# Half of a softmax's subtraction of the maximum made by an accumulating transfer

## The edit

From round 12 on, VectorE writes the negated maximum to a buffer of its own, `less_max` (128 x 128). POOL issues a transfer that adds it to the upper half of the scores (keys 8 to 15), reading `less_max` eight times; VectorE adds it to the lower half. The exponential waits for both, and the next negation waits for the transfer that reads `less_max`.

```diff
--- before.py
+++ after.py
@@ -62,6 +62,7 @@
 PROJECT_AT, XT_AT = 1, 3
 NORMALISE = {0: (0,), 1: (1,), 2: (2, 3)}
 LAG = 2
+SUB_FROM = 12
 Q4 = P // 4
 START_EXPERTS = (FFN_AT - 1, 2)
 MOST = 4
@@ -191,6 +192,7 @@
         ysb = spare[:, 4 * D + NXS * RW:4 * D + NXS * RW + NYS * D].rearrange("p (s c) -> p s c", c=D)
         rden = part(N)
         top_late = part(SZ // 2)
+        less_max = part(N)
         wq = sb("wq", [P, NI * NR * C])
         ident = sb("ident", [P, P])
         perm = sb("perm", [P, P])
@@ -298,7 +300,7 @@
         ready["xsT"], ready["y"] = xsT_ready, y_ready
         vw_ready = sem("vw_ready")
 
-        prod_ready, added = sems("prod_ready", "added")
+        prod_ready, added, max_ready, subtracted = sems("prod_ready", "added", "max_ready", "subtracted")
         s_ready, exp_ready, ev_ready, sum_ready, f_ready = sems("s_ready", "exp_ready", "ev_ready", "sum_ready", "f_ready")
         part_full, part_ready = sems("part_full", "part_ready")
 
@@ -531,6 +533,12 @@
                 pool.wait_ge(prod_ready, n + 1)
                 pool.dma_start(triple(n)[:, e_at(n), :], Bb[:, :], accum_op=ALU.add).then_inc(added, 16)
 
+            def subtract_half(n):
+
+                pool.wait_ge(max_ready, n - SUB_FROM + 1)
+                s = triple(n)[:, e_at(n), SZ // 2:].rearrange("p (g n) -> p g n", n=N)
+                pool.dma_start(s, less_max.unsqueeze(1).broadcast_to([P, H // 2, N]), accum_op=ALU.add).then_inc(subtracted, 16)
+
             pool.wait_ge(route_ready, 1)
             pool.wait_ge(xhat_ready, NG // 2)
             for t in range(SCATTER_FIRST):
@@ -540,6 +548,8 @@
             for n in range(NS):
                 if n < NS - DVE_ADDS:
                     add_score(n + DVE_ADDS)
+                if SUB_FROM <= n + 2 < NS:
+                    subtract_half(n + 2)
                 for t in itertools.islice(later, SCATTERS[n] if n < len(SCATTERS) else 0):
                     if t == TH:
                         pool.wait_ge(route_ready, 2)
@@ -686,6 +696,8 @@
 
             def exp(n):
                 act.wait_ge(s_ready, n + 1)
+                if n >= SUB_FROM:
+                    act.wait_ge(subtracted, 16 * (n - SUB_FROM + 1))
                 act.activation(triple(n)[:, e_at(n), :], triple(n)[:, e_at(n), :], ACT.Exp, scale=SCALE).then_inc(exp_ready, 1)
 
             def evac_xsT(k):
@@ -1242,6 +1254,19 @@
                 dve.tensor_tensor(s.rearrange("p (g n) -> p g n", g=H), s.rearrange("p (g n) -> p g n", g=H),
                                   top[:, 0:N].unsqueeze(1).broadcast_to([P, H, N]), ALU.subtract).then_inc(s_ready, 1)
 
+            def negate(n, before):
+
+                dve.wait_ge(dve_own, before)
+                if n > SUB_FROM:
+                    dve.wait_ge(subtracted, 16 * (n - SUB_FROM))
+                dve.tensor_scalar(less_max, top_late[:, 0:N], -1.0, None, ALU.mult).then_inc(max_ready, 1)
+
+            def subtract_rest(n):
+
+                s = triple(n)[:, e_at(n), 0:SZ // 2].rearrange("p (g n) -> p g n", n=N)
+                dve.wait_ge(max_ready, n - SUB_FROM + 1)
+                dve.tensor_tensor(s, s, less_max.unsqueeze(1).broadcast_to([P, H // 2, N]), ALU.add).then_inc(s_ready, 1)
+
             def exp_v(n, d):
 
                 m, p0 = n % NQ // 2, HP * (n % 2)
@@ -1345,10 +1370,15 @@
                     result(n - 1, weighed)
                 if up:
                     halved = halve(n + 2, SZ // 16, halved)
+                    if n + 2 >= SUB_FROM:
+                        negate(n + 2, halved)
                 if n + 1 < NS:
                     exp_v(n + 1, 0)
                 if up:
-                    subtract(n + 2, halved)
+                    if n + 2 >= SUB_FROM:
+                        subtract_rest(n + 2)
+                    else:
+                        subtract(n + 2, halved)
                 if n + 1 < NS:
                     exp_v(n + 1, 1)
             for _ in range(PRODUCTS):
```

## The program it belongs to

```python
xn = _layernorm(x)
# attention: 16 heads of 2 values, per token group
scores = q @ k.swapaxes(-2, -1) * scale
attn = jax.nn.softmax(scores, axis=-1)
o = (attn @ v).swapaxes(1, 2).reshape(B, S, dim)
s = (o * w.reshape(B, S, dim)) @ w_out
# experts, for the gate
y = jnp.einsum('te,etd->td', onehot, ys)
g = _silu(alpha * y + (1.0 - alpha) * feats)
x = x + s * g
```

## Where the time went without the edit

| what | value |
|---|---|
| median of three runs | 622.73 us (620.71 to 622.82) |
| profiled execution, its own time | 616.64 us |
| its span | 614.8 us |
| busy: VectorE (DVE) / TensorE (PE) / ScalarE (ACT) / POOL | 90% / 78% / 57% / 50% |
| 428 to 487 us: DVE / PE / ACT busy, of 59 us | 59.00 / 53.25 / 34.93 us |
| 487 to 546 us: DVE / PE / ACT busy, of 59 us | 59.00 / 54.74 / 38.18 us |
| software queue of POOL's transfers, 369 to 546 us | 46.9% of 16 DMA engines |

### One profiled run, no edit

How to read it: one execution, slowest core, us unless ns; L and a number is a source line. 1 busy time by engine, 2 the same in 40 slices (tenths; PEclk the granted TensorE clock), 3 DMA queues, 4 the chain that set the end, 5 groups by cost and what they waited for, 6 DMA issues and landing times.

```text
span 614.8 us, 17882 instructions
## 1 busy us (share of the span) xinstructions
PE 477.1 (78%) x7079; PEld 363.0 (59%) x7079; DVE 555.1 (90%) x717; ACT 349.9 (57%) x839; POOL 309.5 (50%) x250
## 2 busy tenths in 40 slices
PE   1757668187976977989968999899898999878514
PEld 1446566065755755776756777667676787655214
DVE  6997899999999798889999999899999999999603
ACT  2666355266653643869644667696565767556530
POOL 3477888788678468222442442224425224474820
PEclk9997758699997998999988899999998999999656
DMA  9998925558569757654697586546866866883997
GB/s 252 271 328 302 320 98 192 127 136 182 112 145 215 156 125 160 131 116 100 136 214 158 118 167 134 120 99 142 157 143 131 170 129 123 167 164 46 248 202 145
DMA packets 87713, 101.20 MB, mean 165 GB/s; under 512 B 6544, under 2 KB 70608, under 8 KB 83792
## 3 DMA queue, kind: packets, MB, share of 16 engines
q0 software_dynamic: 23888, 47.34, 41.2%
q1 hardware_dynamic: 63648, 52.68, 31.0%
q10 hardware_dynamic: 96, 0.03, 0.0%
HBM read 45.34 MB, written 28.47 MB: 120 GB/s over the span
## 4 chain that ended last, share of the span: by engine, by line
DVE 49%; PE 18%; issue 11%; DMA 10%; SPq 4%; POOL 3%; ACT 3%; DVEq 0%; ACTq 0%; POOLq 0%
DVE EXY L1254 9%; DVE Bb L1208 8%; DVE EXY L1200 7%; DVE EXY L1242 7%; DVE WW L1234 6%; PE part_ps L917 4%; DMA z_dram<-XH 3%; PE bank L808 3%; DVE EXY L1059 3%; PE bank L942 3%; PE bank L952 3%; DMA WW<-w_dram 3%; SPq L436 2%; DMA xnT<-z_dram 2%; DVE OO L1035 2%
## 5 line engine op out<-in xcount | busy, mean ns | idle before, releaser
L1254 DVE TENSOR_TENSOR EXY<-EXY,VW 128x2048 f32<-128x2048 f32 x64 | 145.8, 2281 | 13.6 <-ACT EXY L689 11.5
L917 PE MATMUL part_ps<-EXY,ident 32*32 32x384 f32 x4096 | 127.4, 523 | 24.8 <-DVE EXY L1254 18.8
L519 POOL DMA_INDIRECT z_dram<-XH x72 | 130.3, 1809 | 25.2 <-issue 19.4
L532 POOL DMA_DIRECT2D EXY<-Bb x29 | 27.0, 929 | 200.4 <-DVE Bb L1208 200.4
L513 POOL DMA_INDIRECT xs_dram<-XH,slot x64 | 104.0, 1624 | 19.5 <-issue 19.5
L917 PEld LDWEIGHTS part_ps<-EXY,ident 32*32 32x32 f32 x4096 | 69.7, 106 | 61.0 <-DVE EXY L1254 20.8
L702 ACT ACTIVATE WW<-bank,WW 128x128 f32<-128x128 f32 x288 | 82.8, 383 | 17.2 <-PE bank L942 17.2
L739 ACT ACTIVATE parts<-part_ps 128x1536 f32<-128x1536 f32 x32 | 46.5, 1453 | 78.7 <-PE part_ps L917 78.6
L942 PE MATMUL bank<-WW 128*128 128x128 f32 x576 | 81.6, 287 | 7.6 <-ACT WW L702 4.2
L952 PE MATMUL bank<-WW 128*128 x576 | 83.9, 290 | 0.1
L942 PEld LDWEIGHTS bank<-WW 128*128 128x128 f32 x576 | 75.3, 203 | 10.1 <-issue 5.9
(11 more groups left out here) (167 smaller groups left out, 632.4 us busy)
## 6 DMA issues: line engine op xcount, KB each, us to landing
EXY<-Bb POOLq DMA_DIRECT2D x29, 1024.0 KB, 7.9
WW<-w_dram SPq DMA_DIRECT2D x72, 258.0 KB, 3.1
xs_dram<-Bb POOLq DMA_DIRECT2D x6, 780.0 KB, 11.7
XH<-xs_dram SPq DMA_DIRECT2D x72, 65.0 KB, 2.4
EXY<-in_L_attn_x SPq DMA_DIRECT2D x8, 512.0 KB, 5.8
z_dram<-EXY SPq DMA_DIRECT2D x8, 512.0 KB, 8.2
out<-in_L_attn_x SPq DMA_DIRECT2D x8, 512.0 KB, 10.5
x_bg<-in_L_attn_x SPq DMA_DIRECT2D x6, 512.0 KB, 6.3
```

The source lines that it names most:

```text
L519: pool.indirect_dma_start(out=z_dram, in_=ysb[:, k % NYS, :], in_offset=None, out_offset=bass.IndirectOffsetOnAxis(ap=xs[:, k % NXS, D + 1 ...
L917: ins = pe.matmul(part_ps[cols, i, 0:3 * N], ident[rows, rows], triple(n)[rows, :, key * N:(key + 1) * N], start=(g == 0), stop=(g == H // ...
L1254: ins = dve.tensor_tensor(view(triple(n)[:, ev_at(n) + d, :]), view(triple(n)[:, e_at(n), :]), keys(VW[:, m, d, 0, p0:p0 + HP, :]), ALU.mult)
```

## Timing with the edit

Run time went up by 3.3%.

Before 621.72 us, after 643.26 us (medians of four runs); the ratio is 1.033, 95% interval 1.027 to 1.040. The change made the kernel slower by some 21 us. The rows of after are of an execution of 643.8 us, with a span of 642.0 us; those of before are of one of 616.64 us.

A forecast was written before the change was run, and what follows sets the result against it. The prediction took VectorE as busy without a gap, TensorE nearly as full and ScalarE working in order between them. A loss of 27 us against a gain of 17 gave plus 10: 633 us, 8 times in 10 between 610 and 658.

The forecast's parts named there:

- VectorE's saving of 0.85 us a round: VectorE's half subtraction (1.21 us) and negation (0.30 us) replace a 2.28 us subtraction, less the overlap of neighbours.
- all of it, 17 us: The gain on VectorE over 20 rounds, set in full against the 27 us that the transfers would cost.
- if VectorE alone set the pace: Condition on the 17 us gain; VectorE was seen busy without a gap between 428 and 546 us.
- ScalarE would wait for the transfer at the exponential: Scores whole at about 434 to 436 us, exponential at 431.32 us before; the wait holds back expert tiles and TensorE.
- the scatters would be late behind POOL's wait and 512 KB of queue: Expert outputs' scatters stand behind POOL's wait of some 4 us for the maximum and share the queue with 512 KB more.
- ScalarE's direct wait for a free output buffer: ScalarE already waits 9.8 us for scatters in twelve rounds; rounds with three or four tiles should wait 2 to 4 us longer.
- The loss of 27 us: Cost of the transfers through ScalarE's waits and late scatters: 1.5 us a round net of slack, over 18 rounds.

## Review

### Why the prediction was right in direction, and where it missed

The main cause of the slower time is POOL's order: the transfer is issued ahead of the iteration's scatters of expert outputs, which therefore land some 4 to 5 us later. With the transfers issued behind the scatters, and nothing else altered, the kernel took 617.6 us in place of 643.3 us (0.997 and 1.033 of the kernel before on the same chip). The late scatters hold back SyncE's loads of the next rows, these the weights behind them, and TensorE, nearly full, waits: 13.6 us for rows and weights between 250 and 470 us, against 5.9 us with the order mended. That the loss takes this path is read from the waits; no run separates it from the order itself. Slower was forecast, at 633 us in a range of 610 to 658 us; 643.3 us were measured.

- VectorE's saving of 0.85 us a round was nearly right: its busy time fell by 15.9 us in 20 rounds. That all of it, 17 us, would count against the cost of the transfer was wrong. With the half subtraction alone and no transfer (the upper half left out) the kernel took 611.3 us, a gain of 1.2%, 7.5 us. The step that failed is "if VectorE alone set the pace", a condition that the sum then took as met. The forecast had TensorE at 53.25 of 59 us busy before it; that TensorE is what capped the gain is likely, but was not shown by a run of its own. Here the term was mis-sized by 10 us.
- That ScalarE would wait for the transfer at the exponential, and so hold back TensorE, was wrong as a cause. The step took one round in which ScalarE came to the exponential 1 us after the subtraction and read it as every round. In the trace of the changed kernel no such wait appears. With the transfer led into idle columns, so that nobody waited for it in its twelve rounds, the kernel took 633.2 us, against 629.5 us with the wait: the same within their intervals. With the transfers issued behind the scatters such waits did come, 19.5 us in 220, and the kernel still was 3.6% faster, some 23 us.
- That the scatters would be late behind POOL's wait and 512 KB of queue was right, and is the cause. The prediction gave it the second place, and named another path: ScalarE's direct wait for a free output buffer. That wait doesn't go with the loss. Between 250 and 470 us it was 9.8 us in the changed kernel and 5.7 us before, but 8.8 us in the fastest kernel, that without transfers, and 11.0 us in the one with transfers of 64 KB, which took as long as the kernel before. TensorE's waits for rows and weights do go with it: of ten kernels measured, 4.6 to 6.8 us in the five without transfers or with a cost of up to 0.5 us each, 12.3 to 15.2 us in the five with 0.9 us or more each.
- The two parts of the delay, the wait for the maximum and the 512 KB in the queue, partly replace one another. With the wait and only 64 KB a transfer the twenty cost 0.4 us each; with the 512 KB and no wait they cost 1.5 us each, as much as with it, since the scatters then start earlier but land 8.5 and not 6.5 us later.
- The loss of 27 us was forecast for the transfers and 28 us measured (4.5% between the kernels with and without them), by a reason half of which was wrong: that its size came out is luck. The sum missed by 10 us because the gain did.
- Traffic by itself was a rival and fell: with the transfers behind the scatters the DMA engines were busy for 0.93 of the stretch from 250 to 470 us, against 0.87 in the kernel as changed. Bytes count only together with the place: 512 KB ahead of the scatters cost 0.9 us or more each, 512 KB behind them up to 0.5 us.
- The forecast had no term for TensorE's clock. In the changed kernel its mean between 250 and 470 us was 0.94, with transfers issued behind the scatters 0.98, and over the whole kernel TensorE was busy for 5.6 us more with the same matmuls (482.7 us, against 477.1 us both before and with the transfers behind the scatters). The clock was lowest, 0.53, where TensorE had stood idle, so this part of the loss likely comes with the waits; no run shows it apart.

The Trainium skill says on the page "DMA: Bandwidth & Descriptors", section "Issuing engines are not separate DMA queues", that transfers started by different engines run on the same 16 DMA engines and interleave. The runs agree: a load of rows from SyncE's queue landed in 2.4 us (median, 250 to 470 us) without the transfers, in 3.1 us with twelve of them into idle columns, and in 4.6 us with all twenty behind the scatters. The loads of weights don't follow the traffic so plainly: 3.2 us without transfers, 6.8 us with the twelve into idle columns, but 4.0 us where these don't wait for the maximum, and 5.8 us with transfers of 64 KB. Where the transfers stand behind the scatters they took 6.3 us, and TensorE waited for weights only 1.4 us in 220: there a late landing alone cost little.

What stays open: why the change with the transfers behind the scatters, at 0.997, does not come down to the 0.988 of no transfer. The intervals, 0.993 to 1.001 and 0.981 to 0.995, just overlap, so a part may be noise. The exponential's waits of 19.5 us are not needed for such a remainder: twelve transfers into idle columns behind the scatters, for which it doesn't wait, left the kernel at 0.998.

### What to carry to other kernels

A transfer that is moved onto an engine's queue takes a place in that engine's program order, and what stands behind it pays: ask for the transfers issued after it who waits for them, before asking who waits for the new one. Put a transfer that must wait for something behind those that are ready, if its own consumer has the slack. A cause of this kind need not show as a wait for the new transfer; look at when the engine takes up the old ones.

### What the runs showed of the hardware that was not expected

The size of the pieces counts for an accumulating transfer within SBUF. 512 KB took 4.6 us of all 16 DMA engines in 1,024 pieces of 512 bytes and 2.7 us in 128 pieces of 4 KB; 64 KB in 128 pieces of 512 bytes took 0.63 us. The queue counts 1,040 packets for the first and 144 for the last, which makes some 70 ns of one engine a packet in both. (The transfer in large pieces also read other data, each byte once and not eight times.) The Trainium skill, page "DMA: Bandwidth & Descriptors", section "Why small descriptors are slow (HBM only)", says that transfers from SBUF to SBUF don't suffer from small descriptors; for these accumulating ones the measurement differs, by a factor of 1.7.

POOL needed 1.6 us to issue the transfer of 1,024 pieces, 0.9 us for one of 128 pieces, whether that carried 64 KB or 1 MB. Issued right behind a scatter, the 1,024 pieces took 2.25 us.
